# Four rearrangements in a fused attention and feed-forward kernel: LayerNorm and loads at the start, W2's slots, masks on VectorE, Q turned by its transfer

## The diff under test

At the start, GpSimd's LayerNorm scalars of the first tile no longer stand behind a wait for K's weights and the issue of V's; the second tile's stay behind V's issue. Wq's first group is loaded at step 6. The third x tile is loaded ahead of the tables of the rotation, and its statistics come after the first eviction of xnT. W2's load, its butterflies, its Hadamard products and stores come seven slots later, its first two loads in slots 1 and 5, and the first loads of stage three in slot 242 in place of 235. The masks are added by VectorE to the scores in PSUM, ahead of the maximum. Q is stored untransposed, and the transfer that loads it in stage two transposes it; the gate has four staging buffers in place of two. Two hunks that only declare semaphores are left out.

```diff
 
 def bfly_of(slot):
 
-    q, r = divmod(slot, 7)
-    return (q, r - 1) if q < NCH and r >= 1 else None
+    q, r = divmod(slot - 7, 7)
+    return (q, r - 1) if 0 <= q < NCH and r >= 1 else None
 
 def had_of(slot):
 
-    q, r = divmod(slot, 7)
+    q, r = divmod(slot - 7, 7)
     return [(q - 1, 2 * r), (q - 1, 2 * r + 1)] if 1 <= q <= NCH and r < 4 \
         else []
-
-
-def had_before(slot):
-
-    q, r = divmod(slot, 7)
-    return 8 * min(max(q - 1, 0), NCH) + (2 * min(r, 4) if 1 <= q <= NCH
-                                          else 0)
 
 def proj_at(n):
...
     w3_in = nc.dram_tensor("w3", [NA, 128, D], F32, kind="ExternalInput").ap()
     out_d = nc.dram_tensor("out", [T, D], F32, kind="ExternalOutput").ap()
 
-    q_scr = nc.dram_tensor("q_scr", [GK * NT, 128, 512], BF16,
+    q_scr = nc.dram_tensor("q_scr", [GK * NT, 4, 128, 128], BF16,
                            kind="Internal").ap()
     g_scr = nc.dram_tensor("g_scr", [GK * NT, 128, 512], BF16,
                            kind="Internal").ap()
...
         COS = top.tile("COS", NT * 64, F32)
         SIN = top.tile("SIN", NT * 64, F32)
         LOGP = top.tile("LOGP", NT, F32)
-        TRIU = top.tile("TRIU", 128, BF16)
-        TRIL = top.tile("TRIL", 128, BF16)
+        TRIUL = top.tile("TRIUL", 256, BF16)
+        TRIU, TRIL = TRIUL[:, 0:128], TRIUL[:, 128:256]
         SCAL = top.tile("SCAL", H, F32)
         GN = top.tile("GN", DH, F32)
         LSC = top.tile("LSC", NT * H, F32)
...
         tB = rp.tile("tB", 512, F32)
         tY = rp.tile("tY", 512, F32)
         kqbf = rp.tiles("kqbf", 2, 512, BF16)
-        qst = Region(arena0 + 118 * KB).tiles("qst", 2, 512, BF16)
-        gst = rp.tiles("gst", 2, 512, BF16)
+        gst = Region(arena0 + 116 * KB).tiles("gst", 4, 512, BF16)
         sqj = rp.tiles("sqj", 2, 512, BF16)
 
...
             load_x(1)
 
             e.wait_ge(d_wR[0][1], 16)
+            load_x(2)
             e.dma_start(COS, cin["cos"][:, :]).then_inc(d_rope, 16)
             e.dma_start(SIN, cin["sin"][:, :]).then_inc(d_rope, 16)
-            for j in range(2, 6):
+            for j in range(3, 6):
                 load_x(j)
             for dst, src in ((LOGP, cin["logp"]), (SCAL, scal_in),
                              (HAD, cin["had"]), (TRIU, cin["triu"]),
...
                 load_x(j)
 
             def store_q(m):
-                e.wait_ge(v_kqT, NT + m + 1)
-                e.dma_start(q_scr[m], qst[m % 2]).then_inc(d_qst[m % 2], 16)
+                e.wait_ge(v_kq, NT + m + 1)
+                e.dma_start(q_scr[m].rearrange("h t d -> t h d"),
+                            heads(kqbf[m % 2])).then_inc(d_qst[m % 2], 16)
 
             def store_g(m):
                 e.wait_ge(a_vg, NT + m + 1)
-                e.dma_start(g_scr[m], gst[m % 2]).then_inc(d_gst[m % 2], 16)
+                e.dma_start(g_scr[m], gst[m % 4]).then_inc(d_gst[m % 4], 16)
 
             def load_qg(m):
                 e.wait_ge(d_qst[m % 2], 16 * (m // 2 + 1))
-                e.wait_ge(d_gst[m % 2], 16 * (m // 2 + 1))
+                e.wait_ge(d_gst[m % 4], 16 * (m // 4 + 1))
                 if m >= 3:
                     e.wait_ge(p_s, 4 * (m - 2))
                     e.wait_ge(v_w, 4 * (m - 2))
-                e.dma_start(ql[m % 3], q_scr[m]).then_inc(d_ql[m % 3], 16)
+                e.dma_start(ql[m % 3], q_scr[m].rearrange("h t d -> (h t) d"),
+                            transpose=True).then_inc(d_ql[m % 3], 16)
                 e.dma_start(gl[m % 3], g_scr[m]).then_inc(d_gl[m % 3], 16)
 
             for m in range(GK * NT + LAG):
...
                     store_hidden(n)
                 if n % 4 == 1 and m >= 2:
                     store_s(m - 2)
-                if n == 235:
+                if n == 242:
 
                     for p in range(2):
                         e.wait_ge(d_w2pp[p], 16 * 4 * NCH // 2)
...
                                 op=ALU.mult).then_inc(g_rq, 1)
 
             load_w(0, wk_in[0])
-            e.wait_ge(d_wR[0][2], 16)
-            load_w(1, wv_in[0])
             e.memset(NHALF, -0.5).then_inc(g_half, 1)
             e.wait_ge(g_half, 1)
             layernorm(0)
+            load_w(1, wv_in[0])
             layernorm(1)
-            load_w(2, wq_in[0])
             for n in range(NP + 1):
                 if n + 2 < NT:
                     layernorm(n + 2)
                 if n >= 1:
                     kq_rms(n - 1)
+                if n == 6:
+                    load_w(2, wq_in[0])
                 if n == NT - 2:
                     e.wait_ge(a_xn, NT)
                     load_w(3, wg_in[0])
...
                 e.tensor_tensor(grm(m, 2), grm(m, 1), NHALF, op=ALU.pow
                                 ).then_inc(g_rw, 1)
 
-            load_w2(0)
-            load_w2(1)
             for n in range(NS):
                 aa, c = divmod(n, 4)
+                if n in (1, 5):
+                    load_w2(n // 4)
                 if c == 0 and aa >= 1:
                     if aa + 2 < NA:
                         load_w13(aa + 2)
                     gate_rms(aa - 1)
-                q, r = divmod(n, 7)
+                q, r = divmod(n - 7, 7)
                 if r == 5 and q >= 1 and q + 1 < NCH:
                     e.wait_ge(d_w2pp[(q - 1) % 2], 64 * ((q - 1) // 2 + 1))
                     load_w2(q + 1)
...
                     e.wait_ge(g_rs, n + 1)
                 else:
                     e.wait_ge(g_rq, n - NT + 1)
-                if n >= 2:
+                if 2 <= n < NT + 2:
                     e.wait_ge(p_kqT, n - 1)
+                if n >= NT + 2:
+                    e.wait_ge(d_qst[n % 2], 16 * ((n - NT) // 2))
                 e.tensor_tensor(
                     heads(kqbf[n % 2]), heads(tY),
                     rms(n, 2 if g < 0 else 3).unsqueeze(2).broadcast_to(
                         (128, 4, 128)), op=ALU.mult).then_inc(v_kq, 1)
 
             def evict_kqT(n):
-                g, ti = proj_at(n)
-                m = n - NT
+                ti = n
                 e.wait_ge(p_kqT, n + 1)
                 src = pb16(6 + n % 2)[:, 0:512]
-                if g < 0:
-                    e.tensor_copy(
-                        kT.rearrange("p (g t) -> p g t", t=T)[:, :, rows(ti)],
-                        src.rearrange("p (g t) -> p g t", t=128)
-                    ).then_inc(v_kqT, 1)
-                else:
-                    if m >= 2:
-                        e.wait_ge(d_qst[m % 2], 16 * (m // 2))
-                    e.tensor_copy(qst[m % 2], src).then_inc(v_kqT, 1)
-
-            for j in range(3):
-                stats(j)
+                e.tensor_copy(
+                    kT.rearrange("p (g t) -> p g t", t=T)[:, :, rows(ti)],
+                    src.rearrange("p (g t) -> p g t", t=128)
+                ).then_inc(v_kqT, 1)
+
+            stats(0)
+            stats(1)
             evict_xT(0)
             for n in range(NP + 2):
                 if n + 1 < NT:
                     evict_xT(n + 1)
+                if n == 0:
+                    stats(2)
                 if n == 1:
                     e.wait_ge(d_rope, 32)
                 if 1 <= n <= NP:
...
                         LOGP.unsqueeze(2).broadcast_to((128, NT, H)),
                         SCAL.unsqueeze(1).broadcast_to((128, NT, H)),
                         op=ALU.mult).then_inc(v_lsc, 1)
-                if n >= 2:
+                if 2 <= n < NT + 2:
                     evict_kqT(n - 2)
                 if 1 <= n <= NP:
                     rope_sum(n - 1)
...
                                 ).then_inc(v_bf, 1)
 
             def neg_max(u):
+
                 e.wait_ge(p_s, u.n + 1)
+                if u.ti >= 8:
+                    edges = PBIG[:, 0:u.win].rearrange(
+                        "p (n e) -> p n e", e=128)[:, 0:9:8, :]
+                    e.tensor_add(edges, edges, heads(TRIUL)).then_inc(v_mk, 1)
+                else:
+                    edge = PBIG[:, u.win - 128:u.win]
+                    e.tensor_add(edge, edge, TRIL).then_inc(v_mk, 1)
                 if u.n >= 2:
                     e.wait_ge(a_exp, u.n - 1)
+                e.wait_ge(v_mk, u.n + 1)
                 e.reduce_max(smx(u, 0), PBIG[:, 0:u.win], axis=AX.X,
                              negate=True).then_inc(v_mx, 1)
 
...
             for n in range(NS):
                 aa, c = divmod(n, 4)
                 u = UNITS[n]
+                if n == 1:
+
+                    for p in range(4):
+                        e.wait_ge(d_gst[p], 16 * GK * NT // 4)
                 if n + 1 < NS:
                     neg_max(UNITS[n + 1])
                 evict_pT(u)
...
                     e.copy(v_st[:, 512 * n:512 * (n + 1)], pb(5 - n % 2)
                            ).then_inc(a_vg, 1)
                 else:
-                    if m >= 2:
-                        e.wait_ge(d_gst[m % 2], 16 * (m // 2))
-                    e.activation(gst[m % 2], pb(5 - n % 2), AF.Silu
+                    if m >= 4:
```

(20 more changed lines are left out.)

## The program it belongs to

```python
xn = layernorm(x)                        # x: 8 x 2048 x 2048, one 2048 x 2048 a core
q, k, v, g = xn @ Wq, xn @ Wk, xn @ Wv, xn @ Wg    # 16 query heads, 4 key heads of 128
q, k = rotary(rmsnorm(q)), rotary(rmsnorm(k))
q = q * (softmax_scaler * log(position))
mask = (ki <= qi) & (qi - ki <= 1024)    # sliding window
p = softmax(where(mask, q @ k.T / sqrt(128), -1e30))
s = rmsnorm((p @ v) * silu(g)) * gn_weight
hidden = silu(xn @ W1.T) * (xn @ W3.T)   # 8192 wide
f = fwht(hidden) @ W2.T                  # Walsh-Hadamard transform along the 8192
out = x + s * silu(f)
```

## Where the time went without the edit

| what | value |
|---|---|
| time, median of 3 runs | 3682.32 us |
| profiled execution, its own time | 3682.28 us |
| its span on the slowest core | 3680.7 us |
| cores, span | 3674.1 to 3680.7 us |
| mean granted TensorE clock, by core | 0.996 to 0.997 |
| busy: TensorE matmul | 3608.9 us (98%) |
| busy: VectorE | 1765.2 us (48%) |
| busy: VectorE from 900 to 1300 us | 269.05 of 400 us |
| busy: ScalarE, GpSimd | 870.7 us, 462.7 us |
| matmuls that add TRIL, TRIU | 256, 128 |
| transposes of K and Q tiles (kqbf) on TensorE | 320 |
| start of W1's first matmul, two slots in a row | 2000.04 us, 2008.98 us |
| VectorE addition, 128 x 256 f32 | 0.43 us |

### Its profile

One profiled execution on the slowest core, in us unless ns is written; L12 is line 12 of the kernel. 1 busy time (PEld: TensorE's weight loads), 2 busy tenths in 40 slices (PEclk: granted clock), 3 DMA queues, 4 the chain that ended last, 5 costly groups with the idle time before them and its releaser, 6 DMA issues.

```text
span 3680.7 us, 59271 instructions; the slowest of 8 cores (3674.1 to 3680.7 us)
## 1 busy us (share of the span) xinstructions
PE 3608.9 (98%) x20096; PEld 1774.1 (48%) x20096; DVE 1765.2 (48%) x3009; ACT 870.7 (24%) x2357; POOL 462.7 (13%) x813
## 2 busy tenths in 40 slices
PE   4999999999999999999999999999999999999998
PEld 2544444445555455555455555455554444444443
DVE  4644443567676666766667676665541111001111
ACT  3422222223333233332223332233220000000000
POOL 2322221011011110110011010110001111011110
PEclk9999999999999999999999999999999999999999
DMA  9333314244344443434444334442417543653441
GB/s 219 77 72 84 84 46 93 61 102 103 82 101 89 105 99 85 108 87 93 96 104 97 85 94 103 103 98 60 111 33 231 179 137 111 250 165 126 137 137 46
DMA packets 156853, 395.19 MB, mean 107 GB/s; under 512 B 17936, under 2 KB 91792, under 8 KB 140176
## 3 DMA queue, kind: packets, MB, share of 16 engines
q0 software_dynamic: 42112, 163.60, 23.6%
q1 hardware_dynamic: 114448, 227.80, 18.3%
HBM read 403.91 MB, written 109.05 MB: 139 GB/s over the span
## 4 chain that ended last, share of the span: by engine, by line
PE 97%; DMA 2%; DVE 0%; ACT 0%; issue 0%; POOL 0%; SPq 0%; DVEq 0%; POOLq 0%; ACTq 0%
PE PBIG L926 93%; PE PBIG L931 3%; DMA xtr<-x 1%; DMA wR<-wk 0%; DMA g_scr<-gst 0%; DMA hp<-hid_scr 0%; PE PBIG L1012 0%; DVE ST L617 0%; DMA hid_scr<-hidb 0%; ACT xnb L822 0%; DVE gf L810 0%; DVE xr L812 0%; DVE hidb L800 0%; POOL wR L470 0%; DVE xnT L625 0%
## 5 line engine op out<-in xcount | busy, mean ns | idle before, releaser
L926 PE MATMUL PBIG<-xnT,w3T 128*128 128x512 bf16 x4096 | 925.9, 379 | 0.0
L926 PE MATMUL PBIG<-xnT,w1T 128*128 128x512 bf16 x4096 | 925.9, 379 | 0.0
L926 PEld LDWEIGHTS PBIG<-xnT,w3T 128*128 128x128 bf16 x4096 | 397.1, 98 | 468.9
L926 PEld LDWEIGHTS PBIG<-xnT,w1T 128*128 128x128 bf16 x4096 | 389.4, 98 | 423.5
L926 PE MATMUL PBIG<-wR,xnT 128*128 128x512 bf16 x2560 | 571.6, 382 | 6.8 <-ACT gst L852 6.8
L863 ACT ACTIVATE p_bf<-PBIG,ST 128x1152 bf16<-128x1152 f32 (+8 forms) x256 | 250.9, 980 | 857.5 <-DVE ST L729 857.5
L810 DVE TENSOR_TENSOR gf<-gf,sl 128x512 f32<-128x512 f32 x64 | 44.3, 692 | 789.2 <-ACT gf L921 789.2
L926 PEld LDWEIGHTS PBIG<-wR,xnT 128*128 128x128 bf16 x2560 | 248.0, 98 | 294.0 <-issue 14.1
L800 DVE TENSOR_TENSOR hidb<-t,PBIG 128x512 bf16<-128x512 f32 x256 | 176.1, 688 | 349.7 <-PE PBIG L926 348.8
L729 DVE TENSOR_REDUCE ST<-PBIG 128x1 f32<-128x1152 f32 (+8 forms) x256 | 270.4, 1056 | 87.7 <-PE PBIG L926 84.8
L791 DVE SCALAR_TENSOR_TENSOR t<-th,PBIG 128x512 f32<-128x512 f32 x256 | 176.0, 688 | 155.8 <-ACT th L906 153.7
(11 more groups left out here) (78 smaller groups left out, 2958.3 us busy)
## 6 DMA issues: line engine op xcount, KB each, us to landing
w1T<-w POOLq DMA_DIRECT2D x64, 512.0 KB, 7.4
w3T<-w POOLq DMA_DIRECT2D x64, 512.0 KB, 7.7
w2x<-w POOLq DMA_DIRECT2D x32, 1024.0 KB, 8.8
hid_scr<-hidb SPq DMA_DIRECT2D x128, 256.0 KB, 5.0
w2pp<-w2x SPq DMA_DIRECT2D x128, 256.0 KB, 2.9
ring<-w2pp SPq DMA_DIRECT2D x32, 1024.0 KB, 5.4
ringv<-w2pp SPq DMA_DIRECT2D x32, 1024.0 KB, 5.3
hpx<-hid_scr SPq DMA_DIRECT2D x8, 2048.0 KB, 15.3
```

The lines of the kernel that those rows point to most:

```text
L926: return e.matmul(o, l, r, start=s, stop=st, skip_group_check=True)
```

## Forecast, written ahead of the run

The prediction took TensorE, busy 3608.9 of 3680.7 us, to bound the kernel. Masks 21, Q's transposes 14, start 13 and gate 6 sum to 54 us, so 3682 - 54 = 3628 us, range 3608 to 3655.

## Timing with the edit

Run time went down by 1.3%.

The changed kernel takes 3632.53 and 3633.51 us, against 3681.51 to 3682.32 us before: the ratio is 0.9866, with a 95% interval of 0.9843 to 0.989. (Executions in which one die ran at a lower granted clock, two of the four of the changed kernel, are left out of every time and comparison here.) The profiled execution took 3632.53 us, its span on the slowest core is 3630.9 us, and the cores lie between 3628.1 and 3630.9 us at a granted clock of 0.995 to 0.996. Faster by 1.3%, which lies in the class within 2%.

The account below looks back on a forecast made before the run.

Parts of the forecast that it names:

- Masks, forecast 21 us: Stage two: 256 and 128 mask products taken from TensorE, at about 0.055 us each, make 21 us.
- VectorE's addition of 0.43 us fits into its idle time: Slot of 8.94 us: adding the mask takes VectorE about 0.43 us, and it idles 1.22 us ahead of the hidden product.
- Q's transposes, forecast 14 us: Q's 64 times four tile transposes taken from TensorE, 256 x 0.055 us, give 14 us.
- The rival in which the transposing load takes 40 us: Stage two: about 62 turned loads each add 4.5 us, time about 3907 us; chance 0.05 of slower by over 2%.
- The start, forecast 13 us: Start: of 49 us TensorE waits for normalised tiles and an xnT eviction, 13 go; K's weights and x tiles must still arrive.
- the first needs V's weights no longer: Start: TensorE's 40.1 us wait for normalised tiles no longer depends on V's weights; part of the 13 us.
- The gate's wait, forecast 6 us: Of 6.8 us behind the gate's eviction, inferred from two staging buffers while weights load, four buffers and later W2 save 6.

## Review

### Why the prediction was right, and where a term was off

The main cause of the measured outcome is that TensorE, which is busy for 98% of the span, has 640 products of 128 columns less to do: 384 that added masks and 256 that transposed Q. With the masks alone put back the kernel took 3654.2 to 3654.8 us, with Q's transposes alone put back 3646.3 to 3647.0 us, where the changed kernel takes 3632.5 to 3633.5. In the traces the first adds 21.3 us to stage two, the second 14.3 us to the projections: 35.6 of the 49.8 us that the span lost. The rest is mainly that a pause of 6.8 us on the gate's staging buffers went, and with it the slow products behind it (9.2 us less in all), and that the start is a few us shorter.

The prediction said 3628 us (3608 to 3655), a gain of 54 us in four terms; measured is a gain of 49.8 us of span, a time of 3632.5 us. The sum came out nearer than its terms: the start gave 8.9 us less than forecast, and by luck the gate and the end of the kernel gave 3.2 and 1.0 us more. Term by term:

- **Masks, forecast 21 us: right.** The price of one, 0.055 us, was read as the distance between the starts of neighbouring products, not as their duration of 0.22 us. With the masks back, stage two took 21.3 us more. The Trainium skill, page "TensorE: Matmul & The Clock Gate", section "Part 1: The HAM clock gate", gives 55.6 ns from start to start for 128 columns at 2.4 GHz; the trace, with its granted clock at 1.00 in that stretch, agrees (0.11 us for two). That VectorE's addition of 0.43 us fits into its idle time also held: its wait for the hidden product went from 1.22 to 0.65 us, and a slot went from 8.94 to 8.83 us.
- **Q's transposes, forecast 14 us: right.** A step of the projections went from 7.13 to 6.91 us, and with them put back the projections took 14.3 us more. The rival in which the transposing load takes 40 us and holds stage two up did not come: one load holds the queue for a median of 1.26 us and lands after 5.8, and stage two takes 2109.8 us with it and 2109.7 us with plain loads.
- **The start, forecast 13 us: too large, it gave 4.1** (2.7 by the medians of the eight cores). The step that failed is "the first needs V's weights no longer": it counted only what the first tile's scalars no longer wait for, which was the arrival of K's weights and then the 2 us in which V's loads are issued. The same edit sends V's weights out at 12.2 us in place of 23.0, 11 us earlier, while x tiles are still on their way. The fourth tile, ready for VectorE at 44.8 us before, was ready at 46.8 after, although it was issued at least 0.8 us earlier. Before:

```profile
23.02 2.11 POOL L470 DMA_DIRECT2D wR<-wv  x4 [19.16 <-DMA wR<-wk]
...
44.78 2.47 DVE L617 BATCH_NORM_STATS2 ST<-xtr 128x6 f32<-128x512 f32 x4 [1.00 <-DMA xtr<-x]
```

and after:

```profile
12.15 2.25 POOL L465 DMA_DIRECT2D wR<-wv  x4 [0.18 <-issue]
...
46.76 2.47 DVE L612 BATCH_NORM_STATS2 ST<-xtr 128x6 f32<-128x512 f32 x4 [13.10 <-DMA xtr<-x]
```

  TensorE's waits fell only from 49.3 to 42.5 us. With V's weights issued at 33.6 us instead, the fourth tile was ready at 35.2 us, the waits were 34.3 us, and the last x tile's transposes started at 143.2 us, 12.1 us ahead of the kernel before: about the 13 us of the forecast. That kernel took 3620.7 to 3623.5 us. No run keeps the rest of the new start and issues them at 23 us; with the whole order of the start set back, which issues them at 22.9 us, the fourth tile was ready between 41.8 and 45.1 us on the eight cores, in place of 45.9 to 48.0, and the kernel took 3635.0 to 3636.7 us, 1.5 to 4.1 more. So nothing gave the missing part back elsewhere.
- **Slow products ate part of what the start won.** 49.3 - 42.5 = 6.8 us of waiting went, yet the last x tile came 4.1 us earlier. The other 2.7 us fit what TensorE lost by running slower behind its pauses. At full pace 16 transposes take 1.06 us and 16 products of 512 columns 3.62; after a pause they took up to 1.87 and 5.47. Added up over the groups ahead of the last x tile, an estimate from these durations, that cost some 5 us before and some 8 after. Before, most of the waiting lay ahead of the second tile's transposes:

```profile
43.64 5.47 PE L926 MATMUL PBIG<-wR,xnT 128*128 128x512 bf16 x16
...
49.84 3.62 PE L926 MATMUL PBIG<-wR,xnT 128*128 128x512 bf16 x16
```

  After, pauses of several us lie between the tiles:

```profile
38.08 1.87 PE L937 MATMUL PBIG<-IDENT,xnb 128*128 128x128 bf16 x16 [8.25 <-ACT xnb L828]
...
54.02 1.86 PE L937 MATMUL PBIG<-IDENT,xnb 128*128 128x128 bf16 x16 [9.93 <-ACT xnb L828]
...
78.19 1.06 PE L937 MATMUL PBIG<-IDENT,xnb 128*128 128x128 bf16 x16
```

  The granted clock shows it in part. The rows below have stretch us, length, busy us and instructions of TensorE, weight load, VectorE, ScalarE and GpSimd, then clock, DMA share, GB/s. Before:

```profile
45.00:60.00 15.00, 13.44 (x82) 6.47 (x80) 10.58 (x20) 8.02 (x20) 3.67 (x11) 1.00 1.01 204
```

  and after:

```profile
30.00:45.00 15.00, 5.79 (x31) 3.37 (x32) 2.74 (x5) 4.15 (x10) 1.20 (x4) 0.77 1.01 233
45.00:60.00 15.00, 5.98 (x34) 3.67 (x35) 10.92 (x21) 5.04 (x11) 4.71 (x12) 0.66 0.91 298
```

  The 1.00 of the first row is not the whole truth: the 16 products that began at 43.64 us took 5.47 us in that kernel too, and the row doesn't show it. So the durations are the better witness here. No run isolates the 2.7 us.
- **The gate's wait, forecast 6 us: right in its cause, too small by a third.** The projections lost 23.5 us, of which Q's transposes are 14.3; the other 9.2 belong here. The forecast had the pause, 6.8 us, but not what follows it: behind the pause 16 products took 5.72 us, where 16 take 3.62 us elsewhere, another 2.1 us, and 6.8 + 2.1 = 8.9. The cause was inferred as two buffers while weights load. With two buffers put back and W2's second load late the wait was 1.2 us on the slowest core and nought on four others; with four buffers and both loads early it was nought. So four buffers suffice, and with two buffers the later second load leaves little of the wait. Two buffers together with both loads early, as before the change, was not run in the new kernel.
- **The end of the kernel** got 1.0 us shorter on the slowest core, which the forecast did not have. It is no gain of the change: before, that core alone had a wait of 1.4 us for a hidden load early in stage three, and the median of the eight cores for this stretch is 898.6 us before and 898.9 after.

The terms add up to 21.3 + 14.3 + 4.1 + 9.2 + 1.0 = 49.9 us, against 49.8 measured on the slowest cores.

### What to carry to other kernels

Where one engine is busy without a gap, price an instruction taken from it by the distance between neighbouring starts, and then check only that its replacement fits into idle time; two terms so found held within 0.3 us. Where the start is bound by transfers, a change that lets one thing go earlier also sends its neighbours in the program earlier: list which transfers move forward, and ask which of them the first tiles need. Here V's weights, not needed by TensorE before about 74 us, went out at 12 us, and that cost 8 us against sending them out at 34. Count a pause of TensorE with the slow products behind it. And compare all cores before explaining 1 us: what only the slowest core shows can be its own.

### What the runs showed of the hardware that was not expected

- A transfer that transposes a 512 x 128 bf16 tile from DRAM lands in a median of 5.8 us, the plain one of the same bytes in 5.9. The kernels scatter by as much as they differ: 5.5 us with plain loads in the kernel with Q's transposes put back, and 5.5 with transposing ones in the kernel with two staging buffers for the gate. Its issue holds SyncE's queue for a median of 1.26 us, where the plain one took 0.32, and the whole kernel moves 207,027 packets in place of 156,853, of which those under 512 B rise from 17,936 to 84,496; with Q's transposes put back it is 156,854 again, so Q's store and load make the difference. The share of the DMA engines' time between 1000 and 2000 us went from 0.43 to 0.53, and is 0.45 with Q's transposes put back. None of it reached TensorE here.
- After a pause of 6.81 us TensorE's next 16 products of 512 columns took 5.72 us, against 3.62 at full clock; from 640 to 660 us the mean granted clock was 0.83, a mix of its two levels of 1.2 and 2.4 GHz. After the pause of 1.25 us in the kernel with two staging buffers for the gate the next 16 took 3.61 us.
- A load placed in a later slot of GpSimd's program was issued no later (608.73 us with the load written for slot 1, 608.89 with it written ahead of slot 0): slots order instructions on a queue only where something ahead of them waits.
